# Decay exponential straight from PSUM, state decay fused, chunk products in 64-column pairs (graph layer and Mamba block, 8 cores)

**Trace summary.** One profiled execution on the slowest core, in us unless ns is written; L12 is line 12 of the kernel. 1 busy time (PEld: TensorE's weight loads), 2 busy tenths in 40 slices (PEclk: granted clock), 3 DMA queues, 4 the chain that ended last, 5 costly groups with the idle time before them and its releaser, 6 DMA issues.

```text
span 206.3 us, 3306 instructions; the slowest of 8 cores (197.6 to 206.3 us)
## 1 busy us (share of the span) xinstructions
PE 173.1 (84%) x920; PEld 115.2 (56%) x920; DVE 143.9 (70%) x447; ACT 126.5 (61%) x326; POOL 94.8 (46%) x128
## 2 busy tenths in 40 slices
PE   0000987599999999989999999979999999999983
PEld 0000434446555554345467676739788766878882
DVE  0308638664586883338866899896889899995782
ACT  2204344467856981246896979845499979396610
POOL 8404305022325582240521282385476949458962
PEclk9999999889999999999997999995999999999999
DMA  5999999999997300000020001000002100210011
GB/s 105 299 163 350 335 318 293 316 323 319 295 324 250 108 3 2 0 0 0 0 54 0 2 0 44 12 0 0 0 3 51 51 5 2 51 53 1 2 53 53
DMA packets 11154, 21.86 MB, mean 106 GB/s; under 512 B 1152, under 2 KB 4352, under 8 KB 11136
## 3 DMA queue, kind: packets, MB, share of 16 engines
q1 hardware_dynamic: 11136, 21.65, 35.5%
HBM read 19.55 MB, written 1.05 MB: 100 GB/s over the span
## 4 chain that ended last, share of the span: by engine, by line
PE 45%; DVE 18%; DMA 16%; issue 10%; ACT 5%; POOL 4%; SPq 1%; POOLq 0%; DVEq 0%
DMA work<-in_adj_t 16%; PE bank L1403 16%; PE bank L1394 5%; PE bank L1472 4%; DVE graph L992 3%; PE bank L1529 2%; PE bank L1530 2%; PE bank L1535 2%; PE bank L1565 2%; PE bank L1532 2%; PE bank L1425 2%; DVE Mx L1022 2%; DVE state L1033 2%; DVE graph L1042 2%; PE bank L1514 2%
## 5 line engine op out<-in xcount | busy, mean ns | idle before, releaser
L1403 PE MATMUL bank<-graph,xd 128*128 128x512 f32 x128 | 64.3, 628 | 3.1 <-DVE xd L871 3.0
L1403 PEld LDWEIGHTS bank<-graph,xd 128*128 128x128 f32 x128 | 23.6, 203 | 25.0 <-issue 23.5
L537 ACT ACTIVATE graph<-graph 128x512 f32<-128x512 f32 (+7 forms) x26 | 19.8, 761 | 28.7 <-DVE graph L844 28.7
L1394 PE MATMUL bank<-ident,graph 128*128 128x128 f32 x120 | 17.5, 284 | 21.7 <-ACT graph L537 21.7
L355 POOL TENSOR_TENSOR rsd<-deg,half 128x1 f32<-128x1 f32 x16 | 12.4, 774 | 48.1 <-DVE deg L857 48.0
L1394 PEld LDWEIGHTS bank<-ident,graph 128*128 128x128 f32 x120 | 14.5, 144 | 31.2 <-ACT graph L537 17.3
L844 DVE TENSOR_TENSOR graph<-graph,work 128x512 f32<-128x512 f32 (+7 forms) x26 | 22.3, 865 | 11.4 <-DMA work<-in_adj_t 11.4
L992 DVE SCALAR_TENSOR_TENSOR graph<-graph,w_late 128x512 f32<-128x512 f32 x36 | 28.5, 815 | 0.9 <-ACT graph L597 0.8
L1472 PE MATMUL bank<-xnT,w_late 128*128 128x512 f32 x40 | 22.3, 648 | 0.7 <-ACT graph L597 0.6
L544 ACT ACTIVATE graph<-bank 128x512 f32<-128x512 f32 (+3 forms) x36 | 18.6, 520 | 5.8 <-PE bank L1394 5.8
L413 POOL TENSOR_TENSOR state<-state,Ex 128x256 f32<-128x256 f32 x15 | 10.7, 714 | 20.9 <-ACT Ex L615 9.5
(11 more groups left out here) (114 smaller groups left out, 357.4 us busy)
## 6 DMA issues: line engine op xcount, KB each, us to landing
graph<-in_adj SPq DMA_DIRECT2D x5, 448.0 KB, 11.6
work<-in_adj_t SPq DMA_DIRECT2D x5, 448.0 KB, 12.0
graph<-in_adj SPq DMA_DIRECT2D x5, 384.0 KB, 13.7
work<-in_adj_t SPq DMA_DIRECT2D x5, 384.0 KB, 14.2
graph<-in_adj SPq DMA_DIRECT2D x5, 320.0 KB, 12.0
work<-in_adj_t SPq DMA_DIRECT2D x5, 320.0 KB, 10.6
graph<-in_adj SPq DMA_DIRECT2D x6, 256.0 KB, 6.0
work<-in_adj_t SPq DMA_DIRECT2D x6, 256.0 KB, 6.7
```

The source lines that it names most:

```text
L537: a_.activation(cols, cols, ACT.Relu, accum_out=rsp[:, j, slot:slot + 1]).then_inc(relu_done, 1)
L1394: ins = t_.transpose(p_mir[m % 4][:, (i - i0) * P:(i - i0 + 1) * P], S_[:, i, k * P:(k + 1) * P], ident[:, :])
L1403: ins = t_.matmul(p_lap[q][:, :], xd[:, k, :], S_[:, k, q * LT:(q + 1) * LT], start=(k == 0), stop=(k == KT - 1))
```

**Starting point.**

| what | value |
|---|---|
| time, median of 3 runs | 205.69 us (204.79 to 206.29) |
| the profiled execution | 207.8 us; span of its slowest core 206.3 us |
| spans of the cores | 197.6 to 206.3 us |
| TensorE busy | 173.1 us (84%), 920 instructions |
| VectorE busy | 143.9 us (70%) |
| ScalarE busy | 126.5 us (61%) |
| GpSimd busy | 94.8 us (46%) |
| chain that ended last | PE 45%, DVE 18%, DMA 16%, issue 10%, ACT 5%, POOL 4% |

**Reference program.**

```python
dA = jnp.einsum('bclh,h->bhcl', dtc, A)
A_cum = jnp.cumsum(dA, axis=-1)
Lmat = jnp.exp(segsum(dA))                      # lower triangle only
xdt = xh * dtc[..., None]
Y_diag = jnp.einsum('bcln,bcsn,bhcls,bcshp->bclhp', Cc, Bc, Lmat, xdt)
decay_states = jnp.exp(A_cum[..., -1:] - A_cum)
states = jnp.einsum('bcln,bhcl,bclhp->bchpn', Bc, decay_states, xdt)
chunk_decay = jnp.exp(A_cum[..., -1])
# h_next = h * chunk_decay + states, over the 16 chunks
Y_off = jnp.einsum('bcln,bchpn,bhcl->bclhp', Cc, prevs, jnp.exp(A_cum))
Y = (Y_diag + Y_off + xh * D[:, None]) * jax.nn.silu(z)
Y = Y * jax.lax.rsqrt(jnp.mean(Y * Y, axis=-1, keepdims=True) + EPS) * norm_w
out = Y @ W_out @ W_lin + b_lin
```

**Modification.** The second pass over the decay is gone: the exponential is taken from PSUM, with the mask added there as 1e30 by one more bf16 product. G is no longer masked, and a minimum with 1 stands in M. The state's decay and its sum are one VectorE operation on half the columns, and GpSimd's pass is gone. The products of `chunk_out` have 64 output columns each, hh = 0 on partitions 0 to 63 and hh = 1 on 64 to 127, without padding. G is made with 128 rows, of which a third copy of C by DMA fills half. ScalarE takes D times x ahead, and the skip is one sum. The first four rows are mirrored in pairs of rows (49 groups in place of 36), constants are made in another order, and the lists of all engines are ordered anew.

```diff
-            def decayed_state(h, c):
-                    g_.tensor_tensor(state[:, 1 - cb, :, :], state[:, cb, :, :], over(Ex[:, cb, :, P - 1], 2, P),
-                                     ALU.mult).then_inc(decay_done, 1)
...
+            def skipped(p, j):
+                act.wait_ge(silu_done[1 + j], p + 1)
+                a_.activation(S_[:, PROMPT + 2 * p + j, 0:SIZES[p] * P], xs[:, j, tokens(p)], ACT.Copy,
+                              scale=dcol[:, j:j + 1]).then_inc(dx_done[j], 1)
...
-                for hh in range(H):
-                    ins = a_.activation(Lx[:, cb, hh, :], p_diff[:, hh * P:(hh + 1) * P], ACT.Relu,
-                                        bias=cum_s[:, h, c * H + hh:c * H + hh + 1])
-                ins.then_inc(relu_l, 1)
-            def exp_l(h, c):
-                act.wait_ge(relu_l, n + 1)
-                a_.activation(Lx[:, cb, :, :], Lx[:, cb, :, :], ACT.Exp, scale=-1.0).then_inc(l_exp, 1)
+                for hh in range(H):
+                    ins = a_.activation(Lx[:, cb, hh, :], p_diff[:, hh * P:(hh + 1) * P], ACT.Exp, scale=-1.0,
+                                        bias=ncum[:, h, c * H + hh:c * H + hh + 1])
+                ins.then_inc(l_exp, 1)
...
-            def masked_g(h, c):
-                v_.tensor_tensor(Gx[:, cb, :], p_tg[cb][:, 320:448], upper[:, :], ALU.mult).then_inc(gx_done, 1)
-            def decayed_g(h, c):
-                v_.tensor_tensor(Mx[:, cb, :, :], over(Gx[:, cb, :], 1, H), Lx[:, cb, :, :], ALU.mult).then_inc(m_done, 1)
+            def decayed_g(h, c):
+                v_.scalar_tensor_tensor(Mx[:, cb, :, :], Lx[:, cb, :, :], 1.0, over(p_tg[cb][:, 384:512], 1, H), ALU.min,
+                                        ALU.mult).then_inc(m_done, 1)
...
-                    for hh in range(2):
-                        rows = slice(hh * DS, (hh + 1) * DS)
-                        own = state[rows, 1 - cb, :, hh * HD:(hh + 1) * HD]
-                        ins = v_.tensor_tensor(own, own, p_y[rows, 2 * P:3 * P].rearrange("p (j d) -> p j d", j=2), ALU.add)
+                    for j in range(2):
+                        ins = v_.scalar_tensor_tensor(state[:, 1 - cb, j, :], state[:, cb, j, :], Ex[:, cb, j, P - 1:P],
+                                                      p_y[:, 2 * P + j * HD:2 * P + (j + 1) * HD], ALU.mult, ALU.add)
...
-                for j in range(2):
-                    xc = xs[:, j, n * P:(n + 1) * P]
-                    ins = v_.scalar_tensor_tensor(xc, xc, dcol[:, j:j + 1], p_y[:, j * P:(j + 1) * P],
-                                                  ALU.mult, ALU.add)
-                ins.then_inc(yst_done, 1)
+                yc = S_[:, PROMPT + 2 * h:PROMPT + 2 * h + 2, c * P:(c + 1) * P]
+                v_.tensor_tensor(yc, p_y[:, 0:2 * P].rearrange("p (j l) -> p j l", j=2), yc, ALU.add).then_inc(yst_done, 1)
...
             def decay_l(h, c):
-                wait(pe, relu_l, n)
+                wait(pe, l_exp, n)
+                t_.matmul(p_diff[:, :], identb[:, :], over(below[:, :], 1, H), start=True, stop=False, skip_group_check=True)
                 for hh in range(H):
                     ins = t_.matmul(p_diff[:, hh * P:(hh + 1) * P], over(minus[:, c * H + hh, 0], 1, P), cumT[:, h, :],
-                                    start=True, stop=True)
+                                    start=False, stop=True, skip_group_check=True)
...
             def chunk_out(h, c):
                 for j in range(2):
-                    y = p_y[:, j * P:(j + 1) * P]
-                    xp = xdtb[:, cb, :]
-                    t_.matmul(y, xp[:, 4 * j * HD:4 * j * HD + P], Mx[:, cb, 2 * j, :], start=True, stop=False)
-                    t_.matmul(y, xp[:, (4 * j + 1) * HD:(4 * j + 1) * HD + P], Mx[:, cb, 2 * j + 1, :],
-                              start=False, stop=False)
-                    t_.matmul(y, state[:, cb, j, :], CE[:, cb, j, :], start=False, stop=True)
+                    for hh in range(2):
+                        half_y = p_y[hh * HD:(hh + 1) * HD, j * P:(j + 1) * P]
+                        t_.matmul(half_y, xdtb[:, cb, 2 * j + hh, :], Mx[:, cb, 2 * j + hh, :], start=(j == 0), stop=False,
+                                  skip_group_check=True)
                 pe.wait_ge(xdd_done, n + 1)
                 for hh in range(2):
-                    ins = t_.matmul(p_y[:, 2 * P:3 * P], Bp[:, cb, (1 - hh) * DS:(1 - hh) * DS + P],
-                                    xdd[:, cb, hh, :, :].rearrange("p j d -> p (j d)"), start=(hh == 0), stop=(hh == 1))
+                    t_.matmul(p_y[hh * HD:(hh + 1) * HD, 2 * P:3 * P], xdtb[:, cb, H, :],
+                              xdd[:, cb, hh, :, :].rearrange("p j d -> p (j d)"), start=False, stop=True, skip_group_check=True)
+                pe.wait_ge(ce_done, n + 1)
+                for j in range(2):
+                    for hh in range(2):
+                        rows = slice(hh * HD, (hh + 1) * HD)
+                        ins = t_.matmul(p_y[rows, j * P:(j + 1) * P], state[rows, cb, j, :], CE[rows, cb, j, :],
+                                        start=False, stop=True, skip_group_check=True)
                 ins.then_inc(mid_mm, 1)
```

More of the change, by code:

```diff
@@ L41 @@
 PROMPT = 8
-WC_SLOT = 6
+EAGER = 4
+WC_SLOT = 17
 SPRAY = 16
@@ L73, in pieces_to @@
     return sum(p[0] < j for p in PIECES)
-MIRRORS = []
+ORDER = []
 for _j in range(KT - 1):
[L80 to L101, removed]
+    if _j < EAGER:
+        ORDER += [(_k, _j - 1, _j + 1) for _k in range(_j + 1, KT)] if _j % 2 else [(_j + 1, _j, _j + 1)]
+    else:
+        _four = _j // 4 * 4
+        ORDER += [(_k, _four, _four + 4) for _k in range(_j + 1, KT)] if _j % 4 == 3 else [(_j + 1, _four, _j + 1)]
+assert sorted((k, i) for k, i0, i1 in ORDER for i in range(i0, i1)) == [(k, i) for k in range(KT) for i in range(k)]
 def mirrors_for(k):
@@ L114, in sum_slots @@
 def sum_slots(j):
-    return pieces_to(j + 1) - pieces_to(j) + (j + 3) // 4
+    return pieces_to(j + 1) - pieces_to(j) + sum(m[0] == j for m in ORDER)
 SLOTS = max(sum_slots(j) for j in range(KT))
@@ L165, in gnn_mamba, with ys @@
         xs = room[:, at0:at0 + 3 * N].rearrange("p (j n) -> p j n", j=3)
+        def ys(t, first, end):
+            g = PROMPT + 2 * group_of(t)
+            a = OUT_START[t] - START[group_of(t)]
+            return S_[:, g + first:g + end, a * P:(a + OUT_SIZES[t]) * P]
         CC = room[:, at0 + 3 * N:at0 + 4 * N]
@@ L319, in _ @@
                 sp.wait_ge(silu_done[0], s + 1)
+                sp.wait_ge(consts_pool, 2)
+                wait(sp, g_mm, START[s - 1] if s >= 2 else 0)
+                sp.dma_start(CG[0:DS, s % 2, 0:SIZES[s] * P], xs[DS:2 * DS, 2, tokens(s)]).then_inc(cg_in, 16)
                 for hh in range(2):
@@ L679, in _ @@
             mirrored(19)
-            relu(18)
             mirrored(20)
+            relu(10)
             mirrored(21)
-            relu(19)
             mirrored(22)
+            relu(11)
             mirrored(23)
             mirrored(24)
-            relu(20)
+            relu(12)
             mirrored(25)
             mirrored(26)
+            relu(13)
             mirrored(27)
-            relu(21)
             mirrored(28)
-            relu(22)
             mirrored(29)
-            relu(23)
+            relu(14)
+            relu(15)
+            relu(16)
             mirrored(30)
+            relu(17)
             mirrored(31)
-            relu(24)
             mirrored(32)
             mirrored(33)
+            mirrored(34)
+            relu(18)
+            mirrored(35)
+            mirrored(36)
+            mirrored(37)
+            mirrored(38)
+            mirrored(39)
+            relu(19)
+            mirrored(40)
+            relu(20)
+            relu(21)
+            mirrored(41)
+            mirrored(42)
+            mirrored(43)
+            relu(22)
+            relu(23)
+            mirrored(44)
+            mirrored(45)
+            mirrored(46)
+            relu(24)
+            mirrored(47)
             relu(25)
-            mirrored(34)
-            mirrored(35)
+            mirrored(48)
+            table(ACT.Exp, 5)
             graph_product(0)
+            a_exp()
+            table(ACT.Exp, 1)
             norm2(0)
             normed_t(0)
-            a_exp()
             exp_dt(0)
@@ L763, in _ @@
-            square(0, 1)
+            exp_l(1, 2)
             tap3(2, 2)
-            exp_l(1, 2)
-            fall_l(1, 3)
+            silu_z(2, 0)
+            silu_z(2, 1)
             exp_e(1, 2)
+            norm2(3)
             exp_l(1, 3)
+            normed_t(3)
+            exp_l(2, 0)
             exp_e(1, 3)
-            silu_z(2, 0)
-            norm2(3)
-            table(ACT.Silu, 2)
+            exp_dt(3)
+            silu_x(2, 0)
+            tap3(3, 0)
+            silu_x(2, 2)
@@ L793, in _ @@
-            fall_l(2, 3)
+            table(ACT.Silu, 4)
+            exp_e(2, 0)
+            exp_l(2, 1)
+            tap3(3, 2)
```

(182 more changed lines are left out.)

594 lines of the change are left out of this document (246 added, 348 removed).

**Effect.** Change in run time: -5.9%.

The kernel takes 194.5 us, median of 4 runs (192.67 to 200.1), against 205.99 us for the kernel before (204.79 to 206.44): a ratio of 0.9413, 95% interval 0.9366 to 0.946, which is about 12 us faster (11.5 us between the two medians). The run of 200.1 was disturbed on one die and is not in the ratio.

A forecast was written before the change was run, and what follows sets the result against it. TensorE and VectorE, taking turns on the chain of waits behind the graph's arrival, were to bound the kernel. Each loses about 0.45 us per chunk, 7.2 over 16, taken as 6: 205.7 - 6 = 199.7 us, range 193.5 to 207.

The forecast's parts named there:

- The stage: First 70 us bring the graph matrix in, DMA 93% busy; new mirror order gains nothing, the chunk work behind it counts.
- TensorE, 0.46 us less per chunk: Chunk output: five pairs of 64-column products take 1.1 us against 1.78, 0.68 less; the added mask product costs 0.22.
- The rival, halves that queue: Chunk output: pair halves run in turn, TensorE gains 0.66 us per chunk, 211 us; slower by over 1% had chance 0.13.
- VectorE, 0.54 us less per chunk: Chunk work: mask times G (0.28 us) goes, two skip operations of 0.34 become one, taken as 0.4.
- Both engines of the path lose 0.45 us, so the kernel loses 7.: Chunk stage: TensorE and VectorE each lose about 0.45 us per chunk, 7.2 us over 16 chunks.
- ScalarE has idle time, so the second pass only shortens a wait.: Decay: ScalarE loses 10.1 us, gains some 5 for D times x; being partly idle, it only shortens the decay wait.
- With the order disturbed: Whole kernel: disturbed order and a tail that stays cut the gain from 7.2 to 6 us.

**Why the prediction was right in sign and half in size.**

The forecast was 199.7 us, 6 us faster; it came out at 194.5, 12 us faster (ratio 0.9413).

The main cause of the measured gain is that the decay of a chunk goes through ScalarE in one pass in place of two, in lists of steps ordered for it. With the second pass put back alone (an exponential of 512 columns, 631 ns, 10.1 us in all), the kernel took 200.18 us, 5.7 of the 12 us, and the share of ScalarE on the chain of waits rose from 17% to 34%. This pays only in lists made for it: with the new operations in the old order the kernel took 217.2 us, with the old operations in the new order 216.65, and with the one-pass decay alone (with its mask product and minimum) put into the lists of before 226.7. The second cause is TensorE's shorter chunk, 0.53 us less each, 8.4 us over 16; at the 0.5 to 0.6 us per us that added TensorE work cost, it is worth some 4 to 5 us. That is an estimate: no run put TensorE's chunk back alone.

- **The stage.** The forecast put the gain behind the first 70 us, in which the graph matrix arrives, and gave the new mirror order nothing. Right in the main: 10.5 us of it lie behind the last relu of the graph part by the traces, and with the graph part of before put back the kernel took 196.35 us, not told apart from 194.5.
- **TensorE, 0.46 us less per chunk.** The size came out, 0.53 us, but not for the reason given, and that is luck. The forecast was 0.68 us off a chunk's output and 0.22 us on for the mask product. The output lost 0.51 us (1.87 to 1.36 on the mean; in the chunk set beside the forecast's own 1.78 us the ten products of 64 output columns took 1.39, not 1.1), and the decay products with the mask gained 0.18. Another 0.20 us went from the transposes and G, as their products of 64 rows now have 128; the forecast put that at nothing. The rate of the narrow products was as forecast, 0.055 us a record, half of a wide one; but each group of one shape began with 0.14 to 0.15 us more than that rate gives (0.59 for eight records in place of 0.44). The rival, halves that queue for 2.2 us a chunk, did not come; its cost over the 1.78 us would have been 0.42 us and not the 0.44 given.
- **VectorE, 0.54 us less per chunk.** About right: 0.28 for the masking of G, 0.26 in the skip (the sum as written, with 0.4 us for the new skip, gives 0.56, and 0.54 only with the 0.42 that it measured), and 0.08 more in M, which got faster. But the part of it that lies in the skip is worth nothing measurable: with D times x put back on VectorE the kernel took 193.73 us.
- **"Both engines of the path lose 0.45 us, so the kernel loses 7."** This step held for one engine in part. With the four products of the old state issued twice, 7.0 us more of TensorE cost 4.4 us and not 7, so TensorE's 8.4 us less are worth some 4 to 5 (the estimate above). Of VectorE's share the skip was worth nothing, and the masking of G was not tried. In the lists of before, narrow products that made a chunk's output 0.3 us shorter gave no gain, not even on cores that kept their clock.
- **"ScalarE has idle time, so the second pass only shortens a wait."** This is the step that missed the main cause. ScalarE was busy 61% of the span before, and its second pass was still worth 5.7 us. The average hid that it was busy 17.11 of 20 us at 100 to 120; after, it is the full engine, 19.72 of 20 us at 140 to 160, with three table loads of 1.283 us among them. The forecast had ScalarE's busy time fall by 5 us; it rose by 3.8, as D times x took 5.9 and five more table loads, which the forecast put at nothing, 6.4. That fits a gain from a shorter way from the products to M more than one from ScalarE's load, but no run held one of the two fixed.
- **"With the order disturbed" and a tail that stays, 1 us off.** Mis-sized, and no term to be added by itself. The same operations took 22.7 us more in the old lists than in the new, and the old operations 10.7 us more in the new lists than in the old.

So the time fell inside the stated range with the gain forecast at half its size, as the step on ScalarE left out the largest part that a run showed.

The Trainium skill, "TensorE: Matmul & The Clock Gate", Part 3, says that products in distinct column groups run concurrently. The rate agrees with it, 0.055 us a record. But with the four products of one kind issued half by half, which leaves a neighbour on the same half at most borders, they took the same 0.59 us and the kernel 194.87, so that these runs do not show that an opposite neighbour is needed; why a narrow record is cheap was not settled.

Open: which of the fused state update, the pass that GpSimd lost and the masking of G carries what is left, as none was put back alone; and how much of the cost of a wrong order is the clock. The two kernels with the operations of one and the lists of the other had mean clocks of 0.935 to 0.963, where the kernel after had 0.973 to 0.999, but waits came with it, and no run held one of the two fixed.

**What to carry to other kernels.**

When every engine runs a fixed list of steps, an operation and its place in the lists are one thing: judge a cheaper operation only with the lists made anew, as the one-pass decay here read 20 us slower in the old lists and was worth 5.7 us in its own. Before calling an engine off the path by its busy share, look at its stretches, and ask which engine is full next once the full one is relieved. What a term of TensorE's time is worth can be estimated from what issuing it twice costs, an edit of one line; here that was 0.5 to 0.6 us per us. And add up an engine's time over all chunks before and after, not over one: here one chunk gave 0.16 us less on TensorE, and the mean of all of them 0.53.

**What the runs showed of the hardware that was not expected.**

- A record of a product with 64 output columns cost 0.055 us, against 0.11 with 128, over 128 moving columns in fp32. The first group after another shape cost 0.14 to 0.15 us more. The products with 48 and 64 rows in the kernel before had such a cost too: a wide product right behind them took 0.42 us in place of 0.22, and the transpose with 64 rows 0.20 in place of 0.11. With two wide products between narrow ones, the wide ones took 0.64 us in place of 0.45. So a mix of shapes eats what narrow products save: 1.65 us a chunk mixed, 1.39 all narrow, 1.78 all wide.
- VectorE's M = min(L, 1)·G, with G read from PSUM, took 681 ns, where the plain product of two SBUF operands took 765 ns. Its convolution taps, unchanged, went from a mean of 815 to 745 ns, and GpSimd's decayed x from 838 to 663 ns. What made them slower before was not tried.
- The number of ScalarE's table loads, 1.283 us each, went with the lists and not with the time: 9 before (206 us), 14 after (194.5) and also with the operations of before in the order of after (216.65), 15 with the one-pass decay in the kernel before (226.7), 17 with the operations of after in the order of before (217.2).
